# x's rows loaded ahead of W0's parts, no products of zeros at the beginning, and a last group with orders of its own

**Profiler page.** One profiled execution on the slowest core, in us unless ns is written; L12 is line 12 of the kernel. 1 busy time (PEld: TensorE's weight loads), 2 busy tenths in 40 slices (PEclk: granted clock), 3 DMA queues, 4 the chain that ended last, 5 costly groups with the idle time before them and its releaser, 6 DMA issues.

```text
span 1121.7 us, 28930 instructions
## 1 busy us (share of the span) xinstructions
PE 1110.6 (99%) x6655; PEld 992.2 (88%) x6655; DVE 880.7 (79%) x1863; ACT 731.6 (65%) x1679; POOL 715.9 (64%) x895
## 2 busy tenths in 40 slices
PE   8999999999999999999999999999999999999997
PEld 8888898899899889889889889889988988988986
DVE  6687787787787787788788778778778778778776
ACT  5677666666666666666766666666666666666663
POOL 6777667667667666666666766766766766565560
PEclk9999999999999999999999999999999999999999
DMA  7665444443443444443444344344344444334320
GB/s 237 219 186 144 124 109 109 119 120 97 126 121 97 119 120 104 126 116 102 124 118 117 102 125 120 97 120 120 96 128 119 100 120 120 91 101 118 101 73 30
DMA packets 199626, 132.79 MB, mean 118 GB/s; under 512 B 153640, under 2 KB 157992, under 8 KB 199600
## 3 DMA queue, kind: packets, MB, share of 16 engines
q1 hardware_dynamic: 194048, 114.90, 37.8%
q0 software_dynamic: 5120, 16.78, 5.3%
q10 hardware_dynamic: 432, 0.80, 0.2%
HBM read 123.99 MB, written 8.40 MB: 118 GB/s over the span
## 4 chain that ended last, share of the span: by engine, by line
PE 97%; DVE 1%; DMA 1%; issue 1%; SPq 0%; ACT 0%; DVEq 0%; ACTq 0%
PE bT L583 12%; PE bO L427 9%; PE bO L428 9%; PE bO L429 9%; PE bQ L429 8%; PE bQ L427 8%; PE bQ L428 8%; PE two_banks L428 7%; PE two_banks L429 7%; PE two_banks L427 7%; PE bK L427 3%; PE bK L429 3%; PE bK L428 3%; PE bW L558 2%; PE bK L570 1%; DMA acc<-in_xt 1%
## 5 line engine op out<-in xcount | busy, mean ns | idle before, releaser
L735 ACT ACTIVATE pt<-bT 128x512 fp32r<-128x512 f32 x321 | 190.7, 595 | 201.4 <-PE bT L583 201.4
L1178 DVE CUSTOM_DVE_ANT_0 pr<-two_banks,mask,small 128x640 f32<-128x640 f32 x256 | 225.4, 881 | 56.3 <-PE two_banks L429 51.3
L1040 DVE TENSOR_TENSOR pt<-bT,pt 128x512 fp32r<-128x512 f32 x321 | 220.2, 687 | 45.6 <-ACT pt L735 39.1
L872 ACT ACTIVATE pr<-pr,small 128x640 f32<-128x640 f32 x256 | 211.2, 825 | 2.6 <-DVE small L1178 2.6
L1507 POOL TENSOR_SCALAR small<-small 128x1 f32<-128x1 f32 x64 | 15.0, 234 | 252.5 <-ACT kwork L865 252.2
L583 PE MATMUL bT<-ident,pr 128*128 128x128 f32 x1280 | 171.3, 273 | 0.3 <-DVE pt L1040 0.3
L427 PE MATMUL two_banks<-kT,qT 128*128 128x320 f32 x512 | 162.9, 318 | 1.6 <-DVE qT L1040 0.8
L428 PE MATMUL two_banks<-kT,qT 128*128 128x320 f32 x512 | 158.0, 309 | 0.0
L429 PE MATMUL two_banks<-kT,qT 128*128 128x320 f32 x512 | 157.7, 308 | 0.0
L583 PEld LDWEIGHTS bT<-ident,pr 128*128 128x128 f32 x1280 | 147.1, 140 | 9.4 <-DVE pt L1040 0.6
L427 PE MATMUL bO<-pt,vs 128*128 128x512 f32 x315 | 123.3, 391 | 0.7 <-DVE acc L1200 0.7
(11 more groups left out here) (286 smaller groups left out, 2817.4 us busy)
## 6 DMA issues: line engine op xcount, KB each, us to landing
xs<-xT_scratch SPq DMA_DIRECT2D x62, 512.0 KB
kraw<-in_kc SPq DMA_DIRECT2D x1024, 16.0 KB
mask<-mask_scratch SPq DMA_DIRECT2D x64, 256.0 KB, 3.8
rope<-rope_scratch SPq DMA_DIRECT2D x62, 256.0 KB, 4.0
wraw<-in_wo SPq DMA_DIRECT2D x31, 256.0 KB, 2.6
wraw<-in_wq SPq DMA_DIRECT2D x28, 256.0 KB, 2.6
wraw<-in_wkv SPq DMA_DIRECT2D x28, 128.0 KB, 2.4
out<-acc SPq DMA_DIRECT2D x8, 256.0 KB, 2.7
```

The source lines that it names most:

```text
L735: return nc.scalar.activation(dst, src, ACT.Copy)
L872: nc.scalar.activation(pr[:, h, :], pr[:, h, :], ACT.Exp, bias=mins[:, h:h + 1], scale=-1.0, accum_out=sums[:, m, h:h + 1]).then_inc(exp_d ...
L1040: return nc.vector.tensor_tensor(dst, src, hi.bitcast(FP32), ALU.subtract)
L1178: nc.vector.tensor_tensor_reduce(out=pr[:, h, :].rearrange("p (a n) -> p a n", a=2), in0=bS, in1=mask[:, m, :].rearrange("p (a n) -> p a n ...
```

**Starting point.**

| what | before |
|---|---|
| time, median of 3 runs | 1124.83 us (1123.85 to 1124.88) |
| the profiled execution's own time | 1123.59 us |
| its span, first to last instruction | 1121.7 us |
| PE busy | 1110.6 us (99%) |
| VectorE (DVE) busy | 880.7 us (79%) |
| ScalarE (ACT) busy | 731.6 us (65%) |
| GpSimd (POOL) busy | 715.9 us (64%) |
| PE's share of the chain that ended last | 97% |
| granted TensorE clock, whole span | 1.000 |

**Reference program.**

```python
# layer 0: a linear layer and a mixture of 8 low-rank experts (rank 16), the best 2 of 8 by logits
base = einsum('btd,od->bto', x, W)
logits = einsum('btd,ed->bte', x, Wr) + 5.0 * one_hot(language_ids)
weights = softmax(top_k(logits, 2))            # spread over the experts as gates
h = einsum('btd,erd->bter', x, A)
x = x + base + 2.0 * einsum('bter,bte,eor->bto', h, gates, B)
# layer 1: attention, 32 query heads on 8 key heads of 128, 512 cached keys and 128 new ones
q, k, v = x @ Wq.T, x @ Wk.T, x @ Wv.T         # q and k: rmsnorm, then rope
k_all, v_all = concat(cache[block_table], new)
probs = softmax(where(valid, q @ k_all.T * D ** -0.5, -1e30))
x = x + (probs @ v_all) @ Wo.T
```

**Patch.** At the beginning the eight products of zeros (`WARM`) are taken out, with the memset that they waited for. The sync queue loads x's rows 2 and 4 ahead of W0's first part, and rows 5, 6, 7 between W0's parts; ScalarE and VectorE take x's rows and W0's parts in another order. In the first group some orders change places. The last group (turn 31, j = 1) is written out with orders of its own on PE, ScalarE and VectorE; its second and fourth heads' scores go to a second pair of banks, `bS2`, made of `bK` and `bW`, which are now one tensor.

```diff
-WARM = 8
-        bQ, bK, bO, bW = (ps(n, [P, 512]) for n in ("bQ", "bK", "bO", "bW"))
+        bQ, bO = (ps(n, [P, 512]) for n in ("bQ", "bO"))
+        bKW = ps("bKW", [P, 1024])
+        bK, bW = bKW[:, 0:512], bKW[:, 512:1024]
+        bS2 = bKW[:, :].rearrange("p (a n) -> p a n", a=2)[:, :, 0:KEYS // 2]
...
# sync queue
             load_x_row(0)
+            load_x_row(2)
+            load_x_row(4)
             load_w0(0)
-            load_x_row(2)
+            load_x_row(5)
             load_w0(1)
+            load_x_row(6)
             load_w0(2)
+            load_x_row(7)
             load_w0(3)
             sp.dma_start(ints[:, :], whole).then_inc(whole_in, 16)
             sp.dma_start(reals[:, :], real).then_inc(real_in, 16)
-            for b in range(4, ROWS):
-                load_x_row(b)
...
# PE, scores()
-                wait(pe, min_done, REP * g + h)
+                last = isinstance(g, int) and g == LAST
+                wait(pe, min_done, REP * g + h - (1 if last and h else 0))
+                to = bS2 if last and h % 2 else bS
...
# PE, first turn
                     scores(t, j, 0)
                     if isinstance(t, int) and t == 0:
                         probs_T(0, 0, 2)
-                        x1_T(7)
                     out_proj(t, j, 3, False, -2)
                     probs_T(t, j, 3, -1)
                     probs_T(t, j, 4, -1)
+                    if isinstance(t, int) and t == 0:
+                        x1_T(7)
...
# PE, beginning
-            pe.wait_ge(zeros_ready, 1)
-            for i in range(WARM):
-                nc.tensor.matmul(bW[:, 0:P], kwork[:, 0, :], kwork[:, 0, :], start=True, stop=True)
...
# PE, last group
-            turn(TURNS - 1, False, False)
+            turn(TURNS - 1, False, False, 0, 1)
...
-            out_proj(TURNS, 0, 3, False, -2)
-            probs_T(TURNS, 0, 3, -1)
-            probs_T(TURNS, 0, 4, -1)
+            scores(TURNS - 1, 1, 0)
+            out_proj(TURNS - 1, 1, 3, False, -2)
+            probs_T(TURNS - 1, 1, 3, -1)
+            probs_T(TURNS - 1, 1, 4, -1)
+            scores(TURNS - 1, 1, 1)
+            scores(TURNS - 1, 1, 2)
+            probs_T(TURNS - 1, 1, 0)
+            values(TURNS - 1, 1)
+            scores(TURNS - 1, 1, 3)
+            probs_T(TURNS - 1, 1, 1)
+            out_proj(TURNS - 1, 1, 0, False)
+            probs_T(TURNS - 1, 1, 2)
+            out_proj(TURNS - 1, 1, 1, False)
+            out_proj(TURNS - 1, 1, 2, False)
+            probs_T(TURNS - 1, 1, 3)
+            out_proj(TURNS - 1, 1, 3, False)
+            probs_T(TURNS - 1, 1, 4)
             last_values(0)
             last_values(1)
...
# ScalarE, beginning
             x_hi(0)
             activations(0)
-            w0_take(0)
-            activations(1)
-            w0_take(1)
-            activations(2)
-            w0_take(2)
-            activations(3)
-            w0_take(3)
-            activations(4)
             x_hi(1)
-            activations(5)
+            for b in range(1, 4):
+                activations(b)
+            for c in range(KT):
+                activations(4 + c)
+                w0_take(c)
             x_hi(2)
-            activations(6)
             x_hi(3)
             lb_take()
-            activations(7)
             for b in range(4, ROWS):
                 x_hi(b)
...
# VectorE, beginning
             x_lo(0)
+            x_lo(1)
             for c in range(KT):
                 w0_rest(c)
-            for b in range(1, 4):
-                x_lo(b)
+            x_lo(2)
+            x_lo(3)
             lb_rest()
             route_logits()
...
# VectorE, first group
+                q_T_lo(0, 0)
                 head_min(0, 0, 3)
-                q_T_lo(0, 0)
...
# VectorE, last group (ScalarE's is written out in the same manner)
+            head_min(TURNS - 1, 1, 0)
+            probs_lo(TURNS - 1, 1, 3, -1)
+            probs_lo(TURNS - 1, 1, 4, -1)
+            add_out(TURNS - 1, 1, 3, -2)
+            sum_inverses(TURNS - 1, 1)
+            head_min(TURNS - 1, 1, 1)
+            head_min(TURNS - 1, 1, 2)
+            o_lo_out(TURNS - 1, 1)
+            probs_lo(TURNS - 1, 1, 0)
+            head_min(TURNS - 1, 1, 3)
+            add_out(TURNS - 1, 1, 0)
+            probs_lo(TURNS - 1, 1, 1)
+            add_out(TURNS - 1, 1, 1)
+            probs_lo(TURNS - 1, 1, 2)
+            probs_lo(TURNS - 1, 1, 3)
+            add_out(TURNS - 1, 1, 2)
+            probs_lo(TURNS - 1, 1, 4)
+            add_out(TURNS - 1, 1, 3)
...
# GpSimd
-            nc.gpsimd.memset(kwork[:, 0, :], 0.0).then_inc(zeros_ready, 1)
```

More of the change, by code:

```diff
@@ L142, in build @@
         bT = [ps("bT0", [P, 512]), ps("bT1", [P, 512])]
-        bQ, bK, bO, bW = (ps(n, [P, 512]) for n in ("bQ", "bK", "bO", "bW"))
+        bQ, bO = (ps(n, [P, 512]) for n in ("bQ", "bO"))
+        bKW = ps("bKW", [P, 1024])
+        bK, bW = bKW[:, 0:512], bKW[:, 512:1024]
+        bS2 = bKW[:, :].rearrange("p (a n) -> p a n", a=2)[:, :, 0:KEYS // 2]
         bKn = bK[:, 2 * HD:3 * HD]
+        LAST = GROUPS - 1
+        pair_bank = [bK[:, 0:2 * HD], bW[:, 0:2 * HD]]
+        last_bank = [halves[0], halves[1], bQ[:, :], bO[:, :]]
         cost, sint = bQ[:, :], bK[:, :]
@@ L185, in build @@
         rope_ready, rope_out, mrow_out = sem("rope_ready"), [sem(f"rope_out{b}") for b in range(ROWS)], sem("mrow_out")
-        out_stored, tail_clear, zeros_ready = sem("out_stored"), sem("tail_clear"), sem("zeros_ready")
+        out_stored, tail_clear = sem("out_stored"), sem("tail_clear")
         def wait(eng, s, n):
@@ L253, in tile_of @@
             return view[:, at((s // PAIRS + 1) % 2), a, at(s % PAIRS), :].rearrange("p k t n -> p (k t n)")
-        LAST = GROUPS - 1
-        pair_bank = [bK[:, 0:2 * HD], bW[:, 0:2 * HD]]
-        last_bank = [halves[0], halves[1], bQ[:, :], bO[:, :]]
         def there(t, j, d):
@@ L493, in scores @@
                     pe.wait_ge(qT_lo, g + 1)
-                wait(pe, min_done, REP * g + h)
+                last = isinstance(g, int) and g == LAST
+                wait(pe, min_done, REP * g + h - (1 if last and h else 0))
+                to = bS2 if last and h % 2 else bS
                 qh = [qT[:, m, a, h, :] for a in range(2)]
                 for i in range(2):
-                    last = mm3(bS[:, i, :], qh, [kT[:, m, a, i * KEYS // 2:(i + 1) * KEYS // 2] for a in range(2)],
+                    last = mm3(to[:, i, :], qh, [kT[:, m, a, i * KEYS // 2:(i + 1) * KEYS // 2] for a in range(2)],
                                True, True)
@@ L620, in out_proj, with turn @@
                 last.then_inc(op_done, 1)
-            def turn(t, wqkv_on, wo_on, j0=0):
-                for j in range(j0, 2):
+            def turn(t, wqkv_on, wo_on, j0=0, j1=2):
+                for j in range(j0, j1):
                     scores(t, j, 0)
@@ L696, in _ @@
                 turn(t, False, False)
-            turn(TURNS - 1, False, False)
+            turn(TURNS - 1, False, False, 0, 1)
             def last_values(i):
                 if i == 0:
-                    pe.wait_ge(kn_lo, GROUPS)
+                    pe.wait_ge(min_done, REP * GROUPS)
                     pe.wait_ge(p_lo, UNITS * LAST + 3)
@@ L706, in last_values @@
                 else:
-                    pe.wait_ge(qT_lo, GROUPS)
                     pe.wait_ge(p_lo, UNITS * GROUPS)
@@ L930, in first_group @@
                 q_square(0, 0)
+                k_new_hi(0, 0)
                 exps(0, 0, 1)
-                k_new_hi(0, 0)
                 x1_hi(4)
@@ L935, in first_group @@
                 k_cache_hi(0, 0)
+                q_T_hi(0, 0)
                 exps(0, 0, 2)
-                q_T_hi(0, 0)
                 values_new_hi(0, 0)
@@ L1021, in last_o_hi @@
                 take(ot[:, 0, 2 * i:2 * i + 2, :].rearrange("p h n -> p (h n)"), pair_bank[i]).then_inc(o_hi, 1)
-            probs_hi(TURNS, 0, 3, -1)
-            probs_hi(TURNS, 0, 4, -1)
+            probs_hi(TURNS - 1, 1, 3, -1)
+            probs_hi(TURNS - 1, 1, 4, -1)
+            exps(TURNS - 1, 1, 0)
+            values_cache_hi(TURNS - 1, 1)
+            exps(TURNS - 1, 1, 1)
+            exps(TURNS - 1, 1, 2)
+            o_hi_out(TURNS - 1, 1)
+            probs_hi(TURNS - 1, 1, 0)
+            probs_hi(TURNS - 1, 1, 1)
+            exps(TURNS - 1, 1, 3)
+            probs_hi(TURNS - 1, 1, 2)
+            probs_hi(TURNS - 1, 1, 3)
+            probs_hi(TURNS - 1, 1, 4)
             last_o_hi(0)
@@ L1177, in head_min @@
                 hold(dve)
-                nc.vector.tensor_tensor_reduce(out=pr[:, h, :].rearrange("p (a n) -> p a n", a=2), in0=bS,
+                src = bS2 if isinstance(g, int) and g == LAST and h % 2 else bS
+                nc.vector.tensor_tensor_reduce(out=pr[:, h, :].rearrange("p (a n) -> p a n", a=2), in0=src,
                                                in1=mask[:, m, :].rearrange("p (a n) -> p a n", a=2),
@@ L1294, in first_group, with turn @@
                 x1_lo(6)
```

(11 more changed lines are left out.)

**After the run.** Change in run time: +0.38%.

| what | after | before |
|---|---|---|
| time, median | 1128.28 us (1125.91 to 1130.61, 8 runs) | 1123.73 us (8 runs) |
| ratio after / before | 1.0038, 95% interval 1.0028 to 1.0047 | |
| the profiled execution's own time | 1129.45 us | 1123.59 us |
| its span | 1127.2 us | 1121.7 us |
| PE busy | 1110.0 us (98%) | 1110.6 us (99%) |

What follows compares the result with a forecast made beforehand. PE was taken to bound the kernel (97% of the span), so only its few idle microseconds could move. Beginning 0.7 lost, first group 0.5 and last group 1.0 gained: -0.8 us, 1124.0 us from 1124.83, range 1122.4 to 1125.8.

Steps and rivals of the forecast that it cites:

- The beginning: From start to the gated rows' transposes: W0's products about 0.3 us earlier, gates some 2 us later; net 0.7 us lost.
- The first group: First group of heads: the 0.8 us wait on qT mostly goes, its lower half made before a head's minimum; gain 0.5 us.
- The last group: Last group: second banks and new order remove waits of 0.7 and 1.3 us; VectorE gives part back; about 1.0 us gained.
- The zeros: At the beginning: taking them out frees nothing by itself; the logits' products, now first, run slowly, some 2 us more.
- The prediction's strongest way to a slower result: Beginning: PE slow through all eight logits' products, routing's delay reaching the first group; about 3 us lost, 1126.3 us; slower 0.04.

**Why the prediction was wrong.**

The forecast was 1124.0 us, 0.8 us faster than before; the measured time is 1128.28 us, 4.5 us slower. The main cause is a wait that the sum did not have. With W0 loaded behind x, GpSimd's page table and mask row, which follow W0 in its order, came about 3 us later, and with them all later work of the sync queue, which issues the transfers and waits for the mask row. The queue stored the fourth rope table 3.17 us later, and VectorE's rotation of row 0's q writes over that table. PE waited 4.3 us there. With the rotated q written to another place the kernel took 1124.79 us, and with GpSimd's tables made first 1124.54 us: in either way 3.5 or 3.7 us of the loss of 4.5 are gone.

- **The beginning, forecast as 0.7 us lost: this is the step that failed.** Its named parts were nearly right. The first logits' products did run slowly (2.15 and 1.85 us for the first two rows, 1.09 us for each of the rest); the routing of rows to experts came 1.41 us later instead of 2; PE waited 1.41 us for the experts' gates instead of 1, and stood 0.33 us behind at that point. W0's products began 1.23 us earlier, not 0.3. But the sum stopped at the gates. It followed PE, ScalarE and VectorE and put GpSimd's tables and the sync queue at nothing, without a reason. In the kernel before PE had no wait on them, but the store landed only some 0.7 us ahead of the rotation.
- **What the late store cost** is more than the wait for it. In the profiled execution VectorE waited 2.15 us; its rotation then took 2.76 us (49.32 to 52.08) instead of 0.75 (45.77 to 46.52), beside GpSimd's subtractions; and PE, after 4.28 us of idleness, ran at a granted clock of 0.50 and lost 1.64 us more. 2.15 + 2.0 + 1.64 is 5.8 us, of 7.07 us by which the first scores came late; the rest is in the main the 1.40 us by which the later routing had put VectorE behind.
- **The first group, forecast as 0.5 us gained, lost 0.9 us** (1122.85 us with the new orders, 1121.93 us with the old, both with the old loads). The wait on qT, the transposed q, went as forecast. But the transposes of x behind layer 0 for row 7 no longer stood between two units of probabilities, and PE waited 1.9 us there instead of 0.3 us. Where the granted clock stayed at 1.00 the traces show 0.4 us of the loss (17.83 us in the changed kernel, 17.45 before, from the group's first scores to the next projection); in the one profiled execution where the clock fell behind these waits it was about 2 us. Where the other 0.5 us of the medians' difference lies, no trace shows.
- **The last group, forecast as 1.0 us gained, gained 1.9 us**: the mechanism held and the size was too small. PE had waited 0.54 us there for a minimum and 1.3 us for the sums, and all of it went: from its q's transposes to the end of the span the group took 32.15 us before and 30.18 us after. VectorE, which was to give part of this back, did not.
- **The zeros** are not the cause: put back into the changed kernel they gave 1129.35 us, and in the traces, taking them out of the old order of loads did not delay W0's products (14.38 us against 14.77). Whether they would help once the wait on the store is gone, no run shows. It is possible: with q written elsewhere and no zeros, W0's products began at 14.98 us, and at 12.45 us with the zeros put back into the changed kernel. The prediction's strongest way to a slower result, PE slow through all eight logits' products, did not come; in the changed kernel's trace the slow stretch ended with the second row.

Taken from run to run, the medians differ by 3.5 us for the wait on the store, 1.9 us for the rest of the new order of loads (1124.79 against 1122.85 us), 0.9 us for the first group, less 1.9 us for the last: 4.4 us. That these meet the whole loss is no proof of each, as every one is the step from one run to the next. The 1.9 us of the loads are read from traces, not tried alone: with q written elsewhere the gated rows' transposes began 1.89 us later than with the old loads (27.28 against 25.39), after W0's products that began 0.60 us later and a wait of 0.86 us for the gates.

**What to carry to other kernels.**

When loads change places, follow every engine that stands behind the moved load in its own fixed order, and above all the queue that issues the transfers: it waits for one engine and then makes all its later stores late. That the profile before shows no wait is no proof of room; look for buffers that are lent to something else until a store lands, and take the time from landing to the next write. The cost of a new wait is not its length alone: in this trace 2.15 us of it became 5.8 us.

**What the runs showed of the hardware.**

- The granted clock stands at 1.00 in the windows from 0 to 12 us of the changed kernel, though the 8 products of a row's logits took 2.15 us at first and 1.09 us later: the clock's column does not show this slow stretch, the durations do. How long it lasts differs between executions: in the traces of the kernels without zeros it ended in the second, the third or the fourth of the eight rows.
- After 4.28 us without a matmul the granted clock was 0.50. In the kernel with the old loads it averaged 0.58 over 4 us after waits of 0.52 and 1.42 us with 0.66 us of matmuls between them; in the traces of the changed kernel and of three others the same waits left it at 1.00.
- The sync queue took 8.22 us to issue 16 page loads of 16 KB, so whatever stands behind them in its order is issued after that.
- The stores of 256 KB took 4.8 us and 5.84 us from issue to landing in the two kernels, among other transfers that kept the 16 DMA engines at a share of 1.04 (40 to 48 us) and 1.02 (43 to 49 us).
